# A masked graph attention: order of ScalarE's work at the head of a slot, a norm in another slot, one mask seed by VectorE, first group's sums, and two output buffers

**Profile.** The page is one execution under the profiler, slowest core; times in us unless marked ns, Lnnn a source line. Parts: engine busy times, 40 slices in busy tenths (PEclk is TensorE's granted clock), DMA queues, the critical chain, the costliest instruction groups (busy, mean ns, idle before and its releaser), DMA issues.

```text
span 669.5 us, 13160 instructions
## 1 busy us (share of the span) xinstructions
PE 643.9 (96%) x3799; PEld 373.0 (56%) x3799; DVE 523.2 (78%) x1448; ACT 572.7 (86%) x1080; POOL 555.1 (83%) x532
## 2 busy tenths in 40 slices
PE   8987999999999999999999999999999999999798
PEld 8653655555555555555555555656565555545354
DVE  4977878888797888878788887888888778778522
ACT  4468999999898999989999998989999898989652
POOL 5227998989988898998989899998989899687982
PEclk9999999999999999999999999999999999999999
DMA  7541643646534364552536464353545434244502
GB/s 228 126 96 54 157 106 98 158 112 163 123 90 117 92 163 112 152 131 88 131 91 158 111 171 116 92 129 84 158 112 143 112 104 96 75 127 111 143 18 79
DMA packets 61062, 79.12 MB, mean 118 GB/s; under 512 B 9152, under 2 KB 35904, under 8 KB 60992
## 3 DMA queue, kind: packets, MB, share of 16 engines
q1 hardware_dynamic: 60992, 78.29, 45.2%
HBM read 19.01 MB, written 8.39 MB: 41 GB/s over the span
## 4 chain that ended last, share of the span: by engine, by line
PE 81%; ACT 6%; issue 4%; DVE 3%; POOL 2%; DMA 2%; SPq 1%; ACTq 0%; POOLq 0%
PE ps_attn L519 17%; PE ps_prob L573 15%; PE ps_job L630 9%; PE ps_max L495 8%; PE ps_job L647 7%; PE ps_prob L569 6%; PE ps_job L640 6%; PE ps_max L573 4%; PE ps_max L532 4%; ACT probsT L879 3%; PE ps_max L602 2%; DVE masked_out L725 2%; DMA stacks<-parts 2%; POOL sums L432 2%; PE ps_job L461 1%
## 5 line engine op out<-in xcount | busy, mean ns | idle before, releaser
L725 DVE CUSTOM_DVE_ANT_0 masked_out<-ps_max,mask 128x512 f32<-128x512 f32 x512 | 323.5, 683 | 26.9 <-PE ps_max L495 26.8
L432 POOL TENSOR_TENSOR sums<-sums,probsT 128x512 f32<-128x512 f32 x248 | 310.3, 1295 | 0.5 <-ACT probsT L879 0.4
L879 ACT ACTIVATE probsT<-ps_prob 128x512 f32<-128x512 f32 x384 | 225.5, 592 | 35.3 <-PE ps_prob L573 29.2
L432 POOL TENSOR_TENSOR sums<-probsT 128x512 f32<-128x512 f32 x128 | 160.8, 1290 | 79.5 <-ACT probsT L879 79.5
L573 PE MATMUL ps_prob<-stacks 98*128 98x512 f32 x384 | 170.3, 444 | 3.6 <-ACT ps_prob L892 3.5
L519 PE MATMUL ps_attn<-probsT,v_sb 128*32 128x512 f32 x1024 | 136.5, 605 | 0.9 <-DVE attnT L792 0.9
L573 PEld LDWEIGHTS ps_prob<-stacks 98*128 98x128 f32 x384 | 72.1, 188 | 114.8 <-ACT ps_prob L892 77.3
L892 ACT ACTIVATE ps_prob<-maskT 128x512 f32<-128x512 f32 x213 | 127.7, 599 | 2.9
L879 ACT ACTIVATE probsT<-ps_max 128x512 f32<-128x512 f32 x128 | 76.4, 597 | 6.2 <-PE ps_max L573 0.9
L892 ACT ACTIVATE ps_max<-maskT 128x512 f32<-128x512 f32 x122 | 72.2, 592 | 7.8 <-DVE row_max L725 7.8
L495 PE MATMUL ps_max<-parts 32*128 32x512 f32 x512 | 68.6, 493 | 10.2 <-ACT probsT L879 7.3
(11 more groups left out here) (118 smaller groups left out, 917.5 us busy)
## 6 DMA issues: line engine op xcount, KB each, us to landing
stacks<-parts SPq DMA_DIRECT2D x384, 128.0 KB, 2.4
y<-in_x_dram SPq DMA_DIRECT2D x16, 512.0 KB, 4.0
out_dram<-y SPq DMA_DIRECT2D x32, 256.0 KB, 2.5
x_in<-in_x_dram SPq DMA_DIRECT2D x15, 512.0 KB, 3.9
adj_raw<-in_adj_dram SPq DMA_DIRECT2D x1, 1024.0 KB, 7.8
stacks<-max_rows SPq DMA_DIRECT2D x64, 8.0 KB, 1.8
x_in<-in_x_dram SPq DMA_DIRECT2D x4, 128.0 KB, 2.1
wq_raw<-in_L_gnn_Wq_dram SPq DMA_DIRECT2D x1, 256.0 KB, 3.8
```

The source lines that it names most:

```text
L432: pool.tensor_tensor(sums[g][:, j, :], first, probsT[k][:, j, :], ALU.add).then_inc(added, 1)
L725: dve.tensor_tensor_reduce(masked_out[i % 2][:, :], ps_max[j][:, :], mask[:, t, :], 1.0, -3e38, ALU.add, ALU.max, row_max[n % DT][:, j, t: ...
L879: act.activation(probsT[k][:, j, :], bank_of(q)[:, :], ACT.Exp).then_inc(probs_ready, 1)
```

**Old kernel.**

| | value |
|---|---|
| median of three runs | 672.34 us |
| the profiled execution, its time | 671.27 us |
| its span in the profile | 669.5 us |
| TensorE busy | 643.9 us (96%) |
| VectorE busy | 523.2 us (78%) |
| ScalarE busy | 572.7 us (86%) |
| GpSimd busy | 555.1 us (83%) |
| TensorE busy from 400 to 480 us | 78.54 us of 80 |
| granted clock of TensorE in that stretch | 1.00 |

**Task.**

```python
h = jnp.maximum(_layernorm(x, axis=-1), 0.0)
x = x + _L0_gnn_ref(h, adj, Wq, bq, Wk, bk, Wv, bv, Wo, bo)

def _L0_gnn_ref(x, adj, ...):
    q = (x @ Wq + bq).reshape(b, n, H, HD)          # k and v alike; H = 8, HD = 32
    scores = jnp.einsum('bqhd,bkhd->bhqk', q, k) / jnp.sqrt(jnp.float32(HD))
    scores = scores + (1.0 - adj)[None, None, :, :] * -1000000000.0
    attn = jax.nn.softmax(scores, axis=-1)
    out = jnp.einsum('bhqk,bkhd->bqhd', attn, v).reshape(b, n, d)
    return out @ Wo + bo
```

**Patch.** ScalarE takes the left-over exponential (that of the last head of the slot before) first in a slot, ahead of the high part, the copy of v and the first seed. The fourth tile of the layer norm is made two slots later, in slot 2 of a batch instead of slot 0, ahead of that slot's first exponential. In slot 3 of a batch the mask of the first head is written by VectorE at the end of the slot before, instead of by ScalarE, and that of the second head by ScalarE, instead of by a matmul. In slot 3 the transposes of the next h come after the job's second part instead of before it, and VectorE takes its first maximum ahead of the low part. For the first group GpSimd adds only two of the four exponential tiles, and TensorE sums that and the other two. The output tile y has two buffers. Semaphore counts follow; lines that only name the buffer of y or declare a semaphore are left out.

```diff
@@ -48,7 +48,9 @@
 
     SCALAR_SOON = (1, 4, 5, 6)
     SCALAR_FOURTH = (1, 5)
-    SCALAR_SECOND = (1, 4, 5, 6)
+    SCALAR_SECOND = (1, 3, 4, 5, 6)
+
+    VECTOR_FIRST = (3,)
     WARM_UP = 68
     KEEP_WARM = 10
     STEPS = 8
@@ -115,7 +117,7 @@
         inv_cols = sb("inv_cols", [P, N // HD])
         inv_sum = sb("inv_sum", [P, N // HD, HD])
         attnT = [[sb(f"attnT{i}{g}", [P, N]) for g in range(DT)] for i in range(2)]
-        y = sb("y", [P, TT, D])
+        y = [sb(f"y{i}", [P, TT, D]) for i in range(2)]
 
         def bank(name):
             return ctx.enter_context(nc.psum_tensor(name, [P, N], fp32))
...
@@ -228,9 +231,12 @@
             return ((j == 1 and s % SLOTS not in SCALAR_SECOND) or (j == 3 and s % SLOTS not in SCALAR_FOURTH) or q < 2
                     or s >= SLOTS * B - MAX_AHEAD)
 
+        def by_vector(q):
+            return not by_matrix(q) and q % G == 0 and q // G % SLOTS in VECTOR_FIRST
+
         def seeds(q):
 
-            return sum(not by_matrix(i) for i in range(q + 1))
+            return sum(not by_matrix(i) and by_vector(i) == by_vector(q) for i in range(q + 1))
 
         def group_summed(s):
@@ -266,7 +272,7 @@
 
             if b < 3:
                 return [None, [-5, -5, -4, -4], [4] * TT][b]
-            return [SLOTS * (b - 3) + i for i in (6, 6, 7, 8)]
+            return [SLOTS * (b - 3) + i for i in (6, 6, 7, 10)]
 
         def tiles_at(s, slots):
@@ -288,9 +294,13 @@
 
             return (s + MAX_AHEAD) * G + max_order(s).index(j) + 1
 
+        def added_blocks(n):
+
+            return TT - 1 if 0 < n < GROUPS - 1 else 1
+
         def adds(n, k, j):
 
-            return (n * (TT - 1) + k - 1) * G + j + 1
+            return (sum(added_blocks(i) for i in range(n)) + k - 1) * G + j + 1
 
         block = ctx.enter_context(nc.Block())
@@ -343,13 +353,14 @@
                                  max_rows[g][:, part, :].bitcast(fp32)).then_inc(max_stacked[g], 16)
 
             def load_residual(b):
-                wait(sp, stored, 32 * b)
-                sp.dma_start(y[:, :, :], x_tiles[b]).then_inc(res_loaded, 16)
+
+                wait(sp, stored, 32 * (b - 1))
+                sp.dma_start(y[b % 2][:, :, :], x_tiles[b]).then_inc(res_loaded, 16)
 
             def store(b, n):
                 wait(sp, job_taken[f"o{n}"], b + 1)
                 tiles = slice(2 * n, 2 * n + 2)
-                sp.dma_start(out_tiles[b][:, tiles, :], y[:, tiles, :]).then_inc(stored, 16)
+                sp.dma_start(out_tiles[b][:, tiles, :], y[b % 2][:, tiles, :]).then_inc(stored, 16)
 
             load_x(2)
             stack_up(0)
...
@@ -446,8 +458,7 @@
                     residual(b - 1)
                 if g == 1 and has(b + 3):
                     inverse_deviation(b + 3)
-
-                for k in range(1, TT if n < GROUPS - 1 else 2):
+                for k in range(1, added_blocks(n) + 1):
                     for j in range(G):
                         add(n, k, j)
                     if n == 0 and k == 1:
@@ -526,11 +537,15 @@
                 if n is None:
                     return
                 if n < GROUPS - 1:
-                    wait(pe, added, adds(n, TT - 1, G - 1))
+                    last = added_blocks(n)
+                    wait(pe, added, adds(n, last, G - 1))
+                    wait(pe, probs_ready, (n + 1) * TT * G)
                     guest(s, 3)
-                    for j in range(G):
-                        mm = pe.matmul(ps_max[3][j * HD:(j + 1) * HD, :], ones[:, :], sums[n % DT][:, j, :],
-                                       start=True, stop=True)
+                    for k in range(last, TT):
+                        for j in range(G):
+                            of = sums[n % DT] if k == last else probsT[k]
+                            mm = pe.matmul(ps_max[3][j * HD:(j + 1) * HD, :], ones[:, :], of[:, j, :],
+                                           start=(k == last), stop=(k == TT - 1))
                     mm.then_inc(sums_done, 1)
 
             def add_last(k):
@@ -568,7 +583,7 @@
                         pe.wait_ge(max_rows_ready, 1)
                     pe.matmul(dst[:, :], mask_diag[:, :], maskT[:, k, :], start=True, stop=False)
                 else:
-                    wait(pe, seeded, seeds(q))
+                    wait(pe, seeded_first if by_vector(q) else seeded, seeds(q))
 
                 pe.matmul(dst[:, :], stacks[g][:KROWS, 1, j, k * P:(k + 1) * P], stacks[g][:KROWS, 0, j, :],
                           start=False, stop=True, skip_group_check=not by_matrix(q)).then_inc(scores_done, 1)
@@ -687,9 +702,14 @@
                 unit(s, 0)
                 job(s, 0)
                 unit(s, 1)
-                turn_h(s)
+
+                late = s >= 0 and s % SLOTS == H_AT
+                if not late:
+                    turn_h(s)
                 job(s, 1)
                 turn_maxima(s)
+                if late:
+                    turn_h(s)
                 unit(s, 2)
                 job(s, 2)
                 unit(s, 3)
@@ -734,6 +754,15 @@
                 dve.tensor_tensor(rows[:, 1, :], turned_bank(n)[:TT * G, :P], rows[:, 0, :].bitcast(fp32),
                                   ALU.subtract).then_inc(max_rows_ready, 1)
 
+            def seed_first(s):
+
+                q = s * G
+                if not 0 <= q < GROUPS * TT * G or not by_vector(q):
+                    return
+                wait(dve, probs_ready, bank_user(q) + 1)
+                dve.tensor_scalar(bank_of(q)[:, :], maskT[:, q // G % TT, :].bitcast(fp32), MASK_SCALE, None,
+                                  ALU.mult).then_inc(seeded_first, 1)
+
             def low_part(s):
 
                 j, b = job_at(s - 1)
...
@@ -836,9 +866,14 @@
                     dve.tensor_tensor(c_row[:, :], ps_job[:, :D], bo_row[:, :], ALU.add).then_inc(c_ready, 1)
                 if s == -7:
                     dve.wait_ge(bias_ready, 1)
-                low_part(s)
                 n = group_summed(s)
-                maximum(s, 0)
+
+                if s >= SLOTS and s % SLOTS == H_AT:
+                    maximum(s, 0)
+                    low_part(s)
+                else:
+                    low_part(s)
+                    maximum(s, 0)
                 maximum(s, 1)
                 maximum(s, 2)
                 if n is None:
@@ -850,6 +885,7 @@
                     invert(n)
                     normalize(n)
                 low_h(s)
+                seed_first(s + 1)
                 layer_norm(s)
                 if s == -8:
                     dve.wait_ge(loaded["adj"], 16)
@@ -875,13 +911,15 @@
                 if j == 0:
                     wait(act, attn_done, (n - 1) * TT + k + 1)
                 if j == 0 and n > 0:
-                    wait(act, added, adds(n - 1, max(k, 1), G - 1))
+                    wait(act, added, adds(n - 1, min(max(k, 1), added_blocks(n - 1)), G - 1))
+                if j == 0 and n == 1 and k > 1:
+                    act.wait_ge(sums_done, 1)
                 act.activation(probsT[k][:, j, :], bank_of(q)[:, :], ACT.Exp).then_inc(probs_ready, 1)
 
             def seed(s, j):
 
                 q = s * G + j
-                if not 0 <= q < GROUPS * TT * G or by_matrix(q):
+                if not 0 <= q < GROUPS * TT * G or by_matrix(q) or by_vector(q):
                     return
                 k = q // G % TT
                 if q < 4:
@@ -952,13 +990,13 @@
 
             for s in range(FIRST_SLOT, LAST_SLOT):
                 tiles = list(tiles_at(s, norm_slots))
+                exponential(s - 1, 3)
                 high_part(s)
                 take_v(s)
                 seed(s, 0)
-                exponential(s - 1, 3)
                 seed(s, 1)
 
-                early = tiles[:len(tiles) // 2]
+                early = tiles[:(len(tiles) + (s % SLOTS == 2)) // 2]
                 for b, t in early:
                     norm(b, t)
```

More of the change, by code:

```diff
@@ L165, in gnn_attention @@
         seeded = sem("seeded")
+        seeded_first = sem("seeded_first")
         scores_done = sem("scores_done")
@@ L376, in _ @@
                 tiles = slice(2 * n, 2 * n + 2)
-                sp.dma_start(out_tiles[B - 1][:, tiles, :], y[:, tiles, :]).then_inc(stored, 16)
+                sp.dma_start(out_tiles[B - 1][:, tiles, :], y[(B - 1) % 2][:, tiles, :]).then_inc(stored, 16)
             sp.wait_ge(stored, 32 * B)
@@ L436, in residual @@
                 pool.wait_ge(c_ready, 1)
-                pool.tensor_tensor(y[:, :, :], y[:, :, :],
+                rows = y[b % 2]
+                pool.tensor_tensor(rows[:, :, :], rows[:, :, :],
                                    c_row[:, :].unsqueeze(1).to_broadcast([P, TT, D]), ALU.add).then_inc(res_ready, 1)
@@ L754, in take_out @@
                 wait(dve, res_ready, b + 1)
-                dve.tensor_tensor(y[:, 2 * n:2 * n + 2, :], ps_job[:, :].rearrange("p (t n) -> p t n", n=D),
```

(6 more changed lines are left out.)

**Outcome.** Slower: a run takes 1.4% more time than it did.

The changed kernel takes 681.5 us (median of four runs, 679.83 to 681.88) against 672.0 us before (median of four); the ratio is 1.0136 with a 95% interval of 1.0115 to 1.0156. It is slower.

The account below looks back on a forecast made before the run. TensorE was taken to bound the steady part, busy 98% of most stretches. From 672.3 us, gains of 3.7, 5.9 and 0.6 and a loss of 19 gave 681 us, set to 678 us for slack; range 664 to 687 us.

Parts of the forecast that it names:

- the sum as first written: Whole kernel: 672.3 - 3.7 - 5.9 - 0.6 + 19 = 681 us, before allowing for other engines' slack.
- The main term of the sum: Slot heads: exponential first delays high part, seed and low part, costing 1.25 us a batch, 19 us over 15 batches.
- the first group's sums: First group: TensorE's 2.6 us wait for the sums goes, two more passes of 1.06 us come, leaving 0.6 us gained.
- The heads: Heads of slots 7 and 0: exponential first, behind a norm, makes them longer by 0.45 us and 0.4 us.
- the seed and the low part together: Slot heads after q or k jobs: high part, seed and low part all come later with the exponential first, some 0.5 us.
- The 0.15 us a batch in slot 2: Head of slot 2: loss from the exponential going first, only 0.15 us because there was slack.
- The 0.25 us a batch in slot 3: Head of slot 3: VectorE's seed helps the scores but the job still waits, a loss of 0.25 us.
- The gains in slot 3: Slot 3: 16 mask matmuls of about 0.23 us go, 3.7 us; the wait before the transposes goes, up to 5.9 us.
- The other engines' slack may absorb some of it: Whole kernel: slack on other engines takes part of the loss, so 678 us is forecast instead of 681 us.
- The other side: Slot heads: early exponentials fill ScalarE's wait for the job's end, heads lose only 0.1 us each: 666 us; faster 0.33.

**Why the prediction was right, and where it was not.**

The main cause: at the heads of slots 7 and 0 ScalarE makes the mask seed of the first head behind a norm, the left-over exponential and the high part, and TensorE waits for that seed. The quad before it is followed by the first scores after 1.87 us instead of 1.43 us in slot 7, and TensorE, which has hardly a gap in the rest of the slot, never wins that back. With only the old order on ScalarE put back the kernel took 667.0 us instead of 681.5 us; with only the new order put into the kernel before, it took 688.7 us instead of 672.2 us (the kernel before, median of 14 runs beside these). Everything else in the change together is a gain of 5.2 us. Some 3 us of the 14.5 us are a stretch at half clock near the start of the profiled execution, whose cause is open (below).

- Forecast: 678 us, slower; measured 681.5 us, the sum as first written 681 us. The main term of the sum has the right cause and nearly the right size; the terms for slots 2 and 3, the transposes and the first group's sums were off, and the stretch at half clock was missing.
- The heads, put at 0.45 us in slot 7 and 0.4 us in slot 0: measured 0.44 and 0.49 us. The way to such a number is to add up starts on one engine: norm, exponential, high part and seed start at 354.74, 355.23, 355.71 and 356.28 us in a slot 7 of the changed kernel, 0.48 to 0.57 us apart. The Trainium skill, TensorE: Matmul & The Clock Gate, section on the 16 sub-arrays, says that ScalarE and VectorE are strict FIFO; the trace agrees, the seed starts at 356.28 us, behind the high part, although the exponential that frees its bank had ended at 354.05 us.
- Which path holds TensorE: the prediction named the seed and the low part together. With the high part ahead of the exponential, so that the low part was on time (0.87 us after the quad), slots 7 and 0 stayed at 4.91 and 5.05 us. So the late seed is enough. That the low part plays no part in the changed kernel is not shown: in slot 7 it started at 356.43 us, and in slot 3, where the job waits for it, the job starts 0.80 us behind it, which would be 357.23 us here, almost the 357.27 us at which the job did start. No kernel had the seed on time and the low part late.
- The 0.15 us a batch in slot 2 did not come: 4.54 us before and after. The slack there took whatever delay there was.
- The 0.25 us a batch in slot 3, since the job would wait for the low part: with only the order changed the slot grew by 0.24 us, but that is luck, as the job there follows the late scores by 0.34 us, as before the change, and does not wait for the low part. In the full change the job does wait for the low part, and ScalarE's order is not why: VectorE takes its first maximum ahead of the low part, and the job starts 1.97 to 1.98 us after the quad with either order on ScalarE. The prediction has no price for this swap on VectorE.
- The gains in slot 3: a mask matmul of 0.23 us and the wait before the transposes, which I took as 5.9 us in 13 batches, 0.45 us each. The matmuls that went are 15 and not 16, since the last batch keeps its own (171 mask matmuls into the banks of heads 0, 1 and 3 before, 156 after). The row of the 5.9 us is idle time of the weight loads. The starts of the matmuls before the change show 0.42 us from the scores to the transposes, where 0.23 us is the pace, so the wait cost 0.19 us, not 0.45:

```profile
330.78 0.39 PE L573 MATMUL ps_prob<-stacks 98*128 98x512 f32 x1
...
331.20 0.66 PE L602 MATMUL ps_max<-ident,normed 128*128 128x128 f32 x4
```

With 0.23 us for the matmul that is 0.42 us; from the job's start to the next quad the slot is shorter by 0.40 us (3.69 us before, 3.29 after), and the job's later start, 0.22 us, leaves 0.18 us. The Trainium skill, Perfetto Trace Analysis, section on TensorE's instructions, says that the reported end of a matmul is estimated and that weight loads can be pulled ahead of running matmuls. The trace agrees: ahead of the first scores of a slot 7 before the change the weight loads are shown idle for 0.84 us, and those scores start with no idle time of TensorE ahead of them.
- The first group's sums, put at a gain of 0.6 us: 2.6 less twice 1.06 is 0.5, and the two passes cost less than that. From the start of the sums to the next scores it is 1.00 us before and 2.71 us after, so the two passes cost 1.71 us in place of a wait of 2.63 us. The slot in which they are taken fell from 9.12 to 8.11 us, and to 8.12 us with the old order put back.
- Missing: the stretch at half clock near 50 us, 3.0 us. In the changed kernel that slot lasted 7.57 us instead of 4.54. It was not there with the old order, nor with the high part ahead of the exponential; in both TensorE waited 0.9 us for the high part instead of 1.37 us. But with only the new order put into the kernel before, it waited 1.37 us as well and the clock stayed at 1.00. So the wait does not explain the stretch, and its cause stays open.
- "The other engines' slack may absorb some of it" was the reason for 678 instead of 681 us, and no slack was found in slots 7 and 0. That the total came near 681 us is luck: the losses were put at 19 us and came to 15.4 us (12.4 us in the heads by the traces, and the 3.0 us of the clock stretch that was not forecast), the gains were put at 10.2 us and came to 5.2 us, and the misses cancel.
- The other side, that the early exponential only fills ScalarE's wait for the job's end: it is true of slot 7 when no norm stands there. With the norms of slots 6 and 7 made earlier, right behind the first two seeds of their slots, the kernel took 674.8 us; slot 7 was back at 4.50 us, slot 0 still lost 0.21 us, and slot 6, with both its norms ahead of its exponentials, lost 0.18 us.

What stays open: in the profiled execution before the change ScalarE waited 1.15 and 1.31 us for the transfers of the stacks in two slots, which took 5.30 and 5.46 us instead of 4.54. That is 1.7 us of the 4.7 us by which its span is longer than that of the kernel with the old order put back. No trace of another kernel shows such a wait, the one with the new order alone included, which has one output buffer. Whether the second buffer has a part in it was not tried.

**What to carry to other kernels.**

When an engine works in order, moving one instruction to the front moves all that stand behind it, and the one to look at is the one that the bottleneck engine needs next; here the seed was urgent, while no slot of the steady part became shorter for having the left-over exponential early. Price the move by the starts on that engine, from the last instruction that is tied to the bottleneck to the result it waits for, and compare that with the moment at which the bottleneck would get there anyway. Price a wait on TensorE by the spacing of matmul starts against their usual pace, and not by the idle time of the weight loads.

**What was not expected of the hardware.**

The granted clock can fall in the middle of the start phase in one kernel and not in its neighbour, and these rows do not say why. In the changed kernel TensorE waited 1.37 us, had been busy for 0.74 us of the 2.00 us from 44.8 to 46.8, and the clock was 0.50 from 48 to 52 us. With the norms made earlier in slots 6 and 7 the wait was 1.39 us and the clock 0.58 from 48 to 52 us. With only the new order put into the kernel before, the wait was 1.37 us again, TensorE had been busy for 0.75 us of the same stretch, and the clock stayed at 1.00. With the high part ahead of the exponential the wait was 0.90 us, TensorE had been busy for 1.01 us, and the clock stayed at 1.00.

The clock fell at other places too. In the kernel with only the new order it was 0.50 from 68 to 72 us, after a wait of 3.0 us for GpSimd, and the slot with that wait took 12.06 us where the kernel before, with a wait of 2.6 us and a clock of 1.00, took 9.12 us. In the kernel before it was 0.57 from 634 to 638 us, near the end, where it was 1.00 in the changed kernel. So a difference of some 3 us between two kernels can be a stretch at half clock alone, and the trace has to be looked at for it. The Trainium skill, TensorE: Matmul & The Clock Gate, part 1, says that the clock has the two levels 1.2 and 2.4 GHz and follows how busy TensorE has been. The two levels agree: the matmuls of the slow stretch start 0.43 us apart instead of 0.23 us. Why two equal waits had different ends no run here shows.
